# Routing of a two-layer attention and expert kernel: clipping moved from GpSimd to ScalarE, bf16 one-hot columns, matmuls regrouped

### What is the reference?

```python
x = L0_attn_x                                   # (2, 1024, 128), so 2048 rows = 16 tiles of 128
xn = _layernorm(x, axis=-1)
x = x + _L0_attn_ref(xn, ...) + _L0_ffn_ref(xn, ...)
xn = _layernorm(x, axis=-1)
x = x + _L1_attn_ref(xn, ...) + _L1_ffn_ref(xn, ...)

# _L1_attn_ref: linear attention, 16 heads of 8
def _feature_map(x):
    return jax.nn.elu(x) + 1.0
q = _feature_map((inputs_q @ Wq + bq).reshape(B, S, H, Dh))
k = _feature_map((inputs_q @ Wk + bk).reshape(B, S, H, Dh))
kv = jnp.einsum('bkhd,bkhm->bhdm', k, v)
out = jnp.einsum('bqhd,bhdm->bqhm', q, kv)
normalizer = jnp.einsum('bqhd,bkhd->bqh', q, k)
out = out / jnp.maximum(normalizer, EPS)[..., None]
return out.reshape(B, S, D) @ Wo + bo

# _L1_ffn_ref: each row goes to two of 8 experts
gout = x @ Wgate + bgate
topv, topi = jax.lax.top_k(gout, 2)
topw = jax.nn.softmax(topv, axis=-1)
combine = jnp.sum(jax.nn.one_hot(topi, E) * topw[..., None], axis=-2)
z = (x @ W1[e] + b1[e]) * (x @ W2[e] + b2[e])   # for every expert e
g = z @ Wg[e] + bg[e]
o = g * jax.nn.sigmoid(g) * (z @ Wl[e] + bl[e])
y = o @ W3[e] + b3[e]
return jnp.einsum('bse,bseh->bsh', combine, y)
```

### What does the change do?

In layer 1's routing, GpSimd keeps of the feature maps only the add for the keys. The exponential is taken of -relu(-x) on ScalarE in place of the minimum on GpSimd; the add for the queries and the count that names each tile's expert go to VectorE; the adding of `bo` goes to the tile stage (still GpSimd), and the adding of layer 0's expert rows goes from VectorE to GpSimd. The 32 one-hot blocks of the inversion become bf16, each scaled by its number plus one, against a bf16 pair of columns (hit, hit times partition) in place of one f32 column. ScalarE makes the second of the pair. VectorE works the source row out of the two sums. The row numbering in DRAM becomes partition-major, and the normalised rows are written twice, once for each of the two choices. Matmuls around the end of layer 0 and the queries take another order, and so does the choice of the best two.

```diff
     f["reset"] = np.broadcast_to(np.arange(P) % T != 0, (P, P))
     f["thresholds"] = np.broadcast_to(P * np.arange(16), (P, 16))
     f["thresholds_one"] = np.ones((P, E))
+    n = np.arange(2 * T)[None]
+    f["row_high"] = 1 + p[:, None]
+    f["row_low"] = np.broadcast_to(n[:, 0:T], (P, T))
     f["part"] = p[:, None]
-    f["hi"] = np.broadcast_to(1 + np.arange(T), (P, T))
-    f["token"] = 1 + P * np.arange(2 * T)[None] + p[:, None]
     b = {"before": p[:, None] < p[None], "not_after": np.where(p[:, None] < p[None], 0, -1), "ones": np.ones((P, P)), "iota": np.broadcast_to(p, (P, P))}
...
-        is_lo = sb("is_lo", [P, T, P], BF16)
-        is_hi = sb("is_hi", [P, 2 * T, J1])
+        is_lo = sb("is_lo", [P, 2 * T, P], BF16)
+        is_hi = sb("is_hi", [P, T, J0])
+        held = sb("held", [P, 2 * T, 2, J1], BF16)
         ids = sb("ids", [P, T, 2, J0], BF16)
...
-            xd = xn1_rows.rearrange("(t p) d -> p t d", p=P)
+            xd = xn1_rows[1:1 + 2 * N, :].rearrange("(p k t) d -> k p t d", k=2, p=P)
             for i in range(4):
                 sp.wait_ge(s_xn2, 4 + i + 1)
                 if i == 3:
                     sp.wait_ge(s_xn, 5)
-                sp.dma_start(xd[:, 4 * i:4 * i + 4, :], xn[:, 4 * i:4 * i + 4, :]).then_inc(s_xnd, 16)
+                for k in range(2):
+                    sp.dma_start(xd[k, :, 4 * i:4 * i + 4, :], xn[:, 4 * i:4 * i + 4, :]).then_inc(s_xnd, 16)
...
-            yd = y1_rows[0:2 * N, :].rearrange("(k t p) d -> k p t d", k=2, p=P)
+            yd = y1_rows[1:1 + 2 * N, :].rearrange("(p k t) d -> k p t d", k=2, p=P)
...
+            def add_rows(n, i):
+                tiles_ = slice(4 * i, 4 * i + 4)
+                pool.wait_ge(s_y0[i], 16)
+                pool.tensor_tensor(xn[:, tiles_, :], xn[:, tiles_, :], gate[:, tiles_].unsqueeze(2).broadcast_to([P, 4, P]), ALU.mult).then_inc(s_gated, 1)
+                pool.wait_ge(s_gated, i + 1)
+                pool.wait_ge(s_x1, n - 1)
+                pool.tensor_tensor(x[:, tiles_, :], x[:, tiles_, :], xn[:, tiles_, :], ALU.add).then_inc(s_added, 1)
...
-            def add_bo(tiles_):
-                shape = [P, tiles_.stop - tiles_.start, P]
-                pool.tensor_tensor(x[:, tiles_, :], x[:, tiles_, :], rows1[:, 2 * P:3 * P].unsqueeze(1).broadcast_to(shape), ALU.add).then_inc(s_bo, 1)
-
-            def key_features(g):
+            for g in range(T // 2):
                 four = slice(2 * (g % 2), 2 * (g % 2) + 2)
                 pool.wait_ge(s_kexp, g + 1)
-                pool.tensor_scalar(kexp[:, four, :], kexp[:, four, :], 1.0, None, ALU.min).then_inc(s_kmin, 1)
-                pool.wait_ge(s_kmin, g + 1)
                 pool.tensor_tensor(kf[:, four, :], kf[:, four, :], kexp[:, four, :], ALU.add).then_inc(s_kf, 1)
-            def query_features(i):
-                pool.wait_ge(s_qe, i + 1)
-                pool.tensor_scalar(qe[:, i % 2, :], qe[:, i % 2, :], 1.0, None, ALU.min).then_inc(s_qmin, 1)
-                pool.wait_ge(s_qmin, i + 1)
-                q_ = qf[:, 512 * i:512 * i + 512]
-                pool.tensor_tensor(q_, q_, qe[:, i % 2, :], ALU.add).then_inc(s_qf, 1)
-
-            def tile_experts():
-                pool.wait_ge(s_ends, 1)
-                for e in range(E - 1):
-                    pool.tensor_scalar(passed[:, e, :], c("iota_j", J1), tiles_end[:, e:e + 1], None, ALU.is_ge).then_inc(s_passed, 1)
-                pool.wait_ge(s_passed, 7)
-                pool.tensor_tensor(passed[:, 0:3, :], passed[:, 0:3, :], passed[:, 3:6, :], ALU.add).then_inc(s_passed, 1)
-                pool.wait_ge(s_passed, 8)
-                pool.tensor_tensor(passed[:, 0:2, :], passed[:, 0:4:2, :], passed[:, 1:8:5, :], ALU.add).then_inc(s_passed, 1)
-                pool.wait_ge(s_passed, 9)
-                pool.tensor_tensor(te_f[:], passed[:, 0, :], passed[:, 1, :], ALU.add).then_inc(s_passed, 1)
-                pool.wait_ge(s_passed, 10)
-                pool.tensor_copy(te[:], te_f[:]).then_inc(s_te, 1)
-
-            pool.wait_ge(s_xn2, 6)
-            add_bo(slice(0, 8))
-            pool.wait_ge(s_xn2, 7)
-            add_bo(slice(8, 12))
-            for g in range(4):
-                key_features(g)
-            pool.wait_ge(s_xn2, 8)
-            pool.wait_ge(s_xn, 5)
-            add_bo(slice(12, 16))
-            for g in range(4, 7):
-                key_features(g)
-            tile_experts()
-            key_features(7)
-            for i in range(NQ):
-                query_features(i)
+            def add_bo(n):
+                tiles_ = slice(2 * n, 2 * n + 2)
+                pool.wait_ge(s_x2, NPAIR)
+                pool.tensor_tensor(x[:, tiles_, :], x[:, tiles_, :], rows1[:, 2 * P:3 * P].unsqueeze(1).broadcast_to([P, 2, P]), ALU.add).then_inc(s_bo, 1)
...
+                if 14 <= i < 14 + NPAIR:
+                    add_bo(i - 14)
...
+                if g >= 2:
+                    act.wait_ge(s_kf, g - 1)
+                act.activation(kexp[:, four, :], kv[:, :, 0:P], ACT.Relu, scale=-1.0).then_inc(s_kneg, 1)
                 act.activation(kf[:, four, :], kv[:, :, 0:P], ACT.Relu)
-                act.activation(kexp[:, four, :], kv[:, :, 0:P], ACT.Exp).then_inc(s_kexp, 1)
                 act.copy(vf[:, four, 0:P], kv[:, :, P:2 * P]).then_inc(s_vf, 1)
+                act.wait_ge(s_kneg, g + 1)
+                act.activation(kexp[:, four, :], kexp[:, four, :], ACT.Exp, scale=-1.0).then_inc(s_kexp, 1)
...
             def query_parts(i):
                 act.wait_ge(s_qp, i + 1)
-                if i >= 2:
-                    act.wait_ge(s_qf, i - 1)
-                act.activation(qf[:, 512 * i:512 * i + 512], q_bank[i % 2][:], ACT.Relu, bias=w("bq", 1))
-                act.activation(qe[:, i % 2, :], q_bank[i % 2][:], ACT.Exp, bias=w("bq", 1)).then_inc(s_qe, 1)
-
-            for i in range(NQ):
-                query_parts(i)
+                qe_, bank_ = qe[:, 512 * i:512 * i + 512], q_bank[i % 2][:]
+                act.activation(qe_, bank_, ACT.Relu, bias=neg_bq[:], scale=-1.0).then_inc(s_qneg, 1)
+                act.activation(qf[:, 512 * i:512 * i + 512], bank_, ACT.Relu, bias=w("bq", 1))
+                act.wait_ge(s_qneg, i + 1)
+                act.activation(qe_, qe_, ACT.Exp, scale=-1.0).then_inc(s_qe, 1)
+
+            query_parts(0)
+            query_parts(1)
+            act.wait_ge(s_hit, 1)
+            act.activation(held[:, :, 1, :], held[:, :, 0, :], ACT.Copy, scale=c("part", 1)).then_inc(s_ids, 1)
+            query_parts(2)
+            query_parts(3)
...
             def inverse1():
-                pe.wait_ge(s_hit, 1)
+                pe.wait_ge(s_ids, 1)
                 for i in range(2 * T):
                     pe.wait_ge(s_islo, T + i + 1)
-                    mm = pe.matmul(inverse_bank[1][:, 0:J1], is_lo1[:, i, :], is_hi[:, i, :], start=(i == 0), stop=(i == 2 * T - 1))
+                    mm = pe.matmul(inverse_bank[1][:, 0:2 * J1], is_lo[:, i, :], held[:, i, :, :], start=(i == 0), stop=(i == 2 * T - 1))
...
-            pe.wait_ge(s_lgread, 2)
-            turn_x1(2)
             pe.wait_ge(s_sub, NU)
             pe.wait_ge(s_parts, 8)
             keys_values(0)
             weigh(NU - 1)
             keys_values(1)
-
-            pe.wait_ge(s_xTs, 7)
+            pe.wait_ge(s_lgread, 2)
             turn_remote(NC - 1)
             sum_kv(0)
             pe.wait_ge(s_x1, NC - 1)
             remote(NC - 1)
-            sum_kv(1)
+            turn_x1(2)
             project(NC - 1)
             keys_values(2)
-            pe.wait_ge(s_x1, NC)
-            logits(1, "Wgate", range(8, 12), M1)
+            sum_kv(1)
+            logits(1, "Wgate", range(8, 12), bank[5])
+            keys_values(3)
             sum_kv(2)
             pe.wait_ge(s_xn, 5)
             turn_x1(3)
-            keys_values(3)
-            logits(1, "Wgate", range(12, 16), M1[:, 4 * E:]).then_inc(s_lg, 1)
-
             keys_values(4)
+            logits(1, "Wgate", range(12, 16), bank[5][:, 4 * E:]).then_inc(s_lg, 1)
...
-            for i in range(NQ):
-                if i >= 2:
-                    pe.wait_ge(s_qe, i - 1)
-                queries(i)
-
+            queries(0)
+            queries(1)
             pe.wait_ge(s_brow, 16 * E)
             pe.transpose(bank[0][:, 0:E * NBC], brow[:], c("ident", E * NBC)[0:E * NBC, :]).then_inc(s_bT, 1)
             inverse1()
+            for i in range(2, NQ):
+                pe.wait_ge(s_qe, i - 1)
+                queries(i)
...
-                hit = is_hi[:].rearrange("p n j -> p (n j)")[:, 0:n * width].rearrange("p (n j) -> p n j", n=n)
+                hit = held[:, :, 0, :] if layer else is_hi[:]
...
             def tokens_at_slots():
-                lo_n, token = lo[:].rearrange("p k t -> p (k t)"), c("token", 2 * T)
+                lo_n = lo[:].rearrange("p k t -> p (k t)")
                 for i in range(2 * T):
```

(131 more changed lines are left out.)

45 lines of the change are left out of this document (20 added, 25 removed).

### What does the profiler show before the change?

How to read it: one execution, slowest core, us unless ns; L and a number is a source line. 1 busy time by engine, 2 the same in 40 slices (tenths; PEclk the granted TensorE clock), 3 DMA queues, 4 the chain that set the end, 5 groups by cost and what they waited for, 6 DMA issues and landing times.

```text
span 462.7 us, 8938 instructions
## 1 busy us (share of the span) xinstructions
PE 378.4 (82%) x2655; PEld 342.2 (74%) x2655; DVE 253.5 (55%) x795; ACT 171.5 (37%) x472; POOL 232.5 (50%) x295
## 2 busy tenths in 40 slices
PE   2867978899899988898957659789999999999800
PEld 0656877688799877777856528789999989999800
DVE  6328677585411466899864870546544434444314
ACT  1514323344455433354422322143344434444322
POOL 8348161978455727253232757424455555555221
PEclk9989889999899999899976756599999999999965
DMA  8860000010163300000000052247688888888153
GB/s 272 256 194 0 2 1 1 9 39 24 46 199 109 110 1 1 0 25 24 1 23 26 0 171 103 51 149 210 201 277 277 266 267 267 280 275 268 46 173 111
DMA packets 35279, 54.99 MB, mean 119 GB/s; under 512 B 4096, under 2 KB 21824, under 8 KB 35232
## 3 DMA queue, kind: packets, MB, share of 16 engines
q1 hardware_dynamic: 31392, 46.16, 32.3%
q0 software_dynamic: 3840, 8.26, 5.6%
HBM read 46.61 MB, written 7.80 MB: 118 GB/s over the span
## 4 chain that ended last, share of the span: by engine, by line
PE 38%; POOL 21%; issue 17%; DVE 15%; DMA 4%; ACT 2%; SPq 1%; DVEq 0%; ACTq 0%; POOLq 0%
POOL y_rows L551 7%; POOL rows L545 6%; PE bank L1029 5%; PE bank L991 4%; PE bank L1085 3%; PE bank L1071 3%; POOL shared L476 3%; PE bank L1013 3%; POOL shared L472 2%; DVE rmax L1538 2%; PE bank L929 2%; PE bank L1301 2%; DMA rows<-xn_rows,from 2%; DVE shared L1551 2%; PE bank L1001 1%
## 5 line engine op out<-in xcount | busy, mean ns | idle before, releaser
L1301 PE MATMUL bank<-kf,shared 128*128 128x128 f32 x624 | 76.2, 275 | 0.0
L1301 PEld LDWEIGHTS bank<-kf,shared 128*128 128x128 f32 x624 | 72.7, 192 | 0.0
L551 POOL DMA_INDIRECT y_rows<-rows,to x39 | 38.4, 985 | 58.7 <-DVE rows L1785 58.7
L1029 PEld LDWEIGHTS bank<-shared 128*128 128x128 f32 x344 | 45.7, 196 | 13.2 <-issue 12.0
L1538 DVE TENSOR_REDUCE rmax<-bank 128x8 f32<-128x512 f32 (+2 forms) x48 | 30.2, 629 | 44.9 <-PE bank L991 28.4
L1778 DVE SCALAR_TENSOR_TENSOR we<-bank,bcol,we 128x128 f32<-128x128 f32 x78 | 23.8, 346 | 53.9 <-ACT we L850 53.9
L1029 PE MATMUL bank<-shared 128*128 128x128 f32 x344 | 48.0, 281 | 6.1 <-DVE remn L1578 6.1
L545 POOL DMA_INDIRECT rows<-xn_rows,from x39 | 37.8, 968 | 20.9 <-issue 11.3
L1287 PE MATMUL bank<-xtT,shared 128*128 128x128 f32 x312 | 43.4, 284 | 0.8 <-ACT xtT L822 0.6
L850 ACT ACTIVATE we<-bank,bcol 128x128 f32<-128x128 f32 x78 | 24.4, 363 | 49.5 <-PE bank L1301 49.5
L1287 PEld LDWEIGHTS bank<-xtT,shared 128*128 128x128 f32 x312 | 39.6, 199 | 1.4 <-ACT xtT L822 0.9
(11 more groups left out here) (245 smaller groups left out, 753.4 us busy)
## 6 DMA issues: line engine op xcount, KB each, us to landing
shared<-in_w1s SPq DMA_DIRECT2D x39, 512.0 KB, 4.6
shared<-in_w1s SPq DMA_DIRECT2D x39, 256.0 KB, 4.1
we<-in_we SPq DMA_DIRECT2D x8, 514.0 KB, 3.4
xn_rows<-xn SPq DMA_DIRECT2D x8, 256.0 KB, 2.4
xn<-y_rows SPq DMA_DIRECT2D x8, 256.0 KB, 4.1
x<-in_x SPq DMA_DIRECT2D x4, 256.0 KB, 3.7
y_rows<-qe POOLq DMA_DIRECT2D x4, 256.0 KB, 6.0
w1s<-in_w1s SPq DMA_DIRECT2D x2, 512.0 KB, 8.7
```

Of the source, the lines that this page charges most:

```text
L551: pool.indirect_dma_start(out=y1_rows, in_=ysb[:, i % 4, :], in_offset=None, out_offset=bass.IndirectOffsetOnAxis(ap=to1[:, i:i + 1].bitca ...
L1029: mm = pe.matmul(bank[4 + g % 2][:, P * i:P * i + P], probT[:, g % 2, P * i:P * i + P], v_, start=True, stop=True)
L1301: mm = pe.matmul(bank[(1, 3)[(k - 1) % 2]][:, P * f:P * f + P], wglb[:, (k - 1) % 4, 2 * F1 * a + P * f:2 * F1 * a + P * f + P], zT2[:, (k ...
```

### How long did it take before?

| | before |
|---|---|
| runs, median (lowest to highest) | 464.14 us (463.18 to 465.5) |
| profiled execution, its own time | 464.5 us |
| its span | 462.7 us |
| TensorE matmul / weight load busy | 378.4 us (82%) / 342.2 us (74%) |
| VectorE busy | 253.5 us (55%) |
| ScalarE busy | 171.5 us (37%) |
| GpSimd busy | 232.5 us (50%) |
| share of the chain that ended last | TensorE 38%, GpSimd 21%, issue 17%, VectorE 15%, DMA 4%, ScalarE 2% |

### Faster or slower?

The edit saved 4.0% of the run time.

The kernel after takes 445.89 us (median of 10 runs, 442.29 to 448.03), the kernel before beside it 463.99 us (10 runs, 462.04 to 469.65). The ratio is 0.9602, 95% interval 0.9563 to 0.9641: 18.1 us less, and inside the forecast range of 440 to 455. The profiled execution took 443.63 us, its span is 441.8 us against 462.7, 20.9 us less. What follows is told in times of these two traces, whose difference is 2.8 us larger than that of the medians.

A forecast was written before the change was run, and what follows sets the result against it. From 200 to about 300 us a serial chain across VectorE, TensorE and GpSimd was taken to bound the kernel, then TensorE; 11 + 3 + 2 + 1 - 1 + 1 = 17 us gained, so 447 us, range 440 to 455.

The forecast's parts named there:

- 11 us from the prefix sum to the first tile: End of layer 1's routing: inversion 12 to 13 us earlier, about 2 us given back; net gain 11 us.
- The count of experts: Routing, before the last key sum: GpSimd's 3.82 us of counting goes, partly parallel to the blocks, already in the 11.
- the inversion's gain: End of the routing: the inversion should end near 275.5 instead of 288.3, a gain of 12 to 13 us.
- The bf16 matmuls: Routing's inversion: matmuls run while one-hot blocks are still being made, ending about a microsecond after the last block.
- The block: VectorE's one-hot blocks: 246 ns in bf16 against 290, about 1.4 us less over 32, paying for the expert count.
- The two last query blocks behind the inversion: Before the first tile: two query blocks, each with one more ScalarE pass, delay it; about 2 us lost.
- The choice of the best two in front of the last sums: At 234.54: TensorE waits 3.75 us for VectorE's choice for eight tiles; moved into later gaps, gains 3 us.
- The additions of expert rows on VectorE: Before the routing's end: four additions of 1.14 us leave VectorE where it leads, a gain of 2 us.
- Small VectorE operations that were slow beside GpSimd: VectorE operations lasting 1.19 us instead of 0.22 while GpSimd works become fewer, a gain of 1 us.
- More ScalarE work among the keys: Layer 1's keys: added ScalarE work there was set as a loss of 1 us.
- the forecast's way to slower: Layer 0's last chunks wait for GpSimd's row additions, ScalarE's key passes limit; routing no earlier, 467 us; slower chance 0.03.
- The larger packets at the end: End of the kernel: larger packets may give 1 us.

### Why was the prediction right, and where its sum was not?

The forecast was 447 us, range 440 to 455; measured were 445.89. The main cause of the 18.1 us is that the source rows of the second expert layer are ready earlier (at 270.17 instead of 288.97 us in the traces), and so the first expert tile starts 18.2 us earlier, while from the first scatter to the last both kernels take the same (131.7 and 131.2 us). That this was the place, and that the tiles, once they run, would not change, was right. Most of it lies in the stretch from the prefix sum, which gives each row its slot, to the source rows: 28.8 us became 17.6. Another 7.6 us lie ahead of the prefix sum in the two traces, which differ by 20.9 us in all. Four parts make all of the gain, within the error: with the f32 inversion, the early choice of the best two, the GpSimd work on keys and count, and the expert rows on VectorE put back together, the kernel took 464.63 us, the same as before (ratio 0.9984, 0.9938 to 1.0031).

By stage, the forecast had 11 us from the prefix sum to the first tile, 5 ahead of it, none in the tiles and 1 at the end; the two traces have 10.6, 7.6, 3.2 and -0.5. So the total was met for the stage that mattered, but what makes up its 11 us was not understood, and that the other terms came to nearly the right sum is in part luck. In the list below a cost of a part put back alone is the difference of two ratios to the kernel before, uncertain by some 3 us, and not the plain difference of the medians.

- The count of experts was said to run beside the one-hot blocks and to be in the inversion's gain already, as if the shorter matmuls alone would bring it. This is the step that was most wrong. With the keys' minimum and the count put back on GpSimd alone, the kernel took 455.19 us, 10.2 us more than after, the largest of the four; 4.9 us of it are seen directly, between the prefix sum and the source rows (22.6 us instead of 17.6), and the rest is not settled. The forecast compared the count only with VectorE's blocks. But behind the count, in GpSimd's order, stood the last key group; its sum on TensorE came before the queries, and the inversion behind the queries. With the count moved behind the last key group and nothing else, 5.5 us of this stretch came back in the trace (17.0 against 22.6 us) and 449.94 us were measured.

- The bf16 matmuls were to run beside the making of their blocks, so that the inversion would end a microsecond after the last block. They did not: the blocks were done at 264.21 us, the inversion started at 266.77 and ended at 269.03. It waits for ScalarE's pass over the second column, and this stands behind six passes over two query blocks in ScalarE's order. That an earlier place for this pass would gain was not tried. In place of 10.13 us the inversion takes 2.26, but an f32 inversion in the new kernel, which needs no such pass, starts 7.1 us behind the prefix sum instead of 14.2, beside the blocks, and ends the routing only 1.8 us later in its trace. As a whole that kernel took 452.16 us, 8.6 more; 3.1 us of the 7.4 in its trace lie ahead of the prefix sum, at a lower granted clock. So the 8 us by which the matmuls got shorter are not 8 us of time. What they are worth depends on whether something else holds them back: with the count still in front, the stretch took 26.9 us with f32 and 22.6 with bf16, 4.3 us apart (the two kernels also differ in the choice and the expert rows, which lie ahead of it).

- The block was mis-sized: 246 ns in bf16 against 290 in f32 was to save 1.4 us over 32. The 246 ns are the duration of one instruction in the trace, the 290 ns are 9.29 us divided by 32. Taken alike, a bf16 block costs 5.52 us / 32, which is 172 ns, and the 32 save 3.8 us: 2.8 by the type (with the f32 inversion in the new kernel the 32 took 8.29 us) and 1.0 because GpSimd is almost silent beside them. In that row of 32 the blocks start 172 ns apart while each lasts 243 ns (median) in the trace, so one overlaps the next.

- The two last query blocks behind the inversion, with a ScalarE pass more in each, a loss of 2 us: too large. From source rows ready to the first tile on ScalarE passed 4.3 us instead of 3.75, a loss of 0.6; most of the work is hidden behind the gather, which took 2.73 us itself before. Two more VectorE operations between the inversion and the source rows, which the forecast did not have, cost another 0.5 us.

- The choice of the best two in front of the last sums, 3 us: right in its mechanism, and its size within the error. Put back alone it cost 5.0 us (449.24 us), and TensorE waits 4.59 us there instead of 1.65, 2.9 more. The granted clock was 0.87 in that stretch and 0.78 in the next, against 1.00 in both in the kernel after; but with the f32 inversion it was 0.90 and 0.59 there without this change, so the clock is not shown to follow from it.

- The additions of expert rows on VectorE, 2 us: borne out by the trace, not to be told by the runs. Put back alone, the kernel took 445.94 us, 1.5 us more by the ratios. From the addition of a chunk's attention in front of them to the one behind them it took 43.9 us with the expert rows on VectorE and 41.4 on GpSimd, both at a granted clock of 1.00; with all four parts put back 44.6, against 42.4 in each of the four other kernels that have them on GpSimd, all at 0.93 around it. Beside GpSimd's additions one VectorE operation of 0.41 us lasted 2.32 us, but VectorE would have waited 1.85 us for TensorE there, and nothing was lost. The Trainium skill, in the page "SBUF — State Buffer", section "Who interferes with whom", has VectorE and GpSimd share one pair of ports under an exclusive lock, and a VectorE instruction with two inputs in SBUF contend with a GpSimd instruction that reads SBUF. The trace agrees: GpSimd's operations of 0.7 to 1.3 us stand beside the one that took 2.32.

- Small VectorE operations that were slow beside GpSimd, 1 us: right in kind. From the logits' arrival to the prefix sum read, VectorE took 6.6 us before and 5.2 after (253.59 to 260.19, 247.31 to 252.55). In the three kernels that have the keys' minimum on GpSimd again it took 6.0 to 6.4 us, in the three others 5.2 to 5.3.

- More ScalarE work among the keys, a loss of 1 us: no run separates it from GpSimd's minimum, in whose place the third pass stands. That GpSimd's additions and the added ScalarE passes would keep the routing from ending earlier, the forecast's way to slower, did not happen: the source rows were ready 18.8 us earlier.

- The larger packets at the end, 1 us: none. The whole execution has 28,207 packets instead of 35,279, and the end, where the rows are read back, takes as long: from the last scatter 21.5 us before, 22.1 after. The Trainium skill, in the page "DMA: Bandwidth & Descriptors", section "Specifications", gives 512 bytes as the size from which a transfer runs at line rate, and the rows before had 512 bytes; that they gained nothing by growing agrees with it.

- The clock was in no term of the sum. Before, TensorE was busy for 3.25 us of the ten from 260 us on, and its granted clock was 0.76, 0.73, 0.61 and 0.54 in the four stretches of ten from there, so that the first tiles ran close to the lower level of 1.2 GHz; after, it was 0.69 from 260 to 270 us and 1.00 from then on. From the first tile to the first scatter 16.8 us became 14.1. This is a gain of 2.8 us in these two traces that the forecast did not have. Four other traces with the same new tile stage took 15.0 to 15.3 us there, at granted clocks of 0.55 to 0.84 from 270 to 280 us, so 1.5 us of it is borne out and the rest may be this one execution's clock.

### What carries over to other kernels?

Before a piece of work is called "beside the path", follow what stands behind it in its own engine's order, not only who reads its result: the count's reader could wait, but the key group queued behind it could not. A faster operation is worth only as much as its other inputs let it: when one operand is made by another engine, look where that pass stands in that engine's order. To judge a part by one trace, compare stretches between the same two instructions, not clock times: an execution can be 2.8 us ahead before the part begins. Compare costs of one kind, spacing with spacing, since here one instruction lasted 243 ns in the trace and added 172 ns to a row of its like.

### What did the runs show of the hardware that was not expected?

- The granted clock of a stretch differs between executions although the work in it is the same: between 240 and 250 us it was 1.00 in the kernel after and with the expert rows on VectorE, and 0.59 with the f32 inversion, whose edit acts only behind that stretch. The part before the prefix sum took 3.1 us longer there. The runs of the kernel after spread from 442.29 to 448.03 us, so effects of 2 us need more than one profile, or stretches at the same clock.
- A gather of 128 rows pays for weight loads beside it: the first one took 2.73 us in the kernel before, whose first 3 MB of weights had been loaded by then, and 5.08 us with the count behind the last key group, where the loads started at 267.3 us and ran into it (DMA engines 89% busy from 270 to 280 us).
- VectorE's 32 bf16 blocks took 5.52 us with GpSimd almost silent and 6.55 with its minimum and count running; the f32 blocks 8.29 (in the new kernel) and 9.29 (before).
